# Attention stage: x and the weight units transposed by DMA, x's row statistics on ScalarE

## The edit

TensorE no longer transposes x (from tile 2 on) and the weight units. ScalarE and VectorE write the high and low half of the rows as they lie, and SyncE turns them with transposing DMAs. The row statistics of tiles from 2 on are a sum and a sum of squares on ScalarE, and GpSimd makes mean, variance, rstd and shift of them. x is loaded one tile further ahead than the weight unit. The ring of PSUM banks serves three jobs in place of five.

```diff
-W_JOB, Q_JOB, OT_JOB, X_JOB, WO_JOB = range(5)
+Q_JOB, OT_JOB, WO_JOB = range(3)
+TURNED = 2 * 16
 # sync
+            def load(t):
+                sp.wait_ge(w_x_done, t - 1)
+                sp.wait_ge(unit_in[t % 2], 16 * (t // 2))
+                load_unit(t, t % 2)
+                if t + 1 < TILES:
+                    sp.wait_ge(x_in[(t + 1) % 2], 16 * ((t + 1) // 2))
+                    load_x(t + 1, (t + 1) % 2)
+            def turn_weight(u):
+                sp.wait_ge(wT_hi, u + 1)
+                sp.dma_start_transpose(by_chunk(Fh[:, u * D:(u + 1) * D]), w_h).then_inc(w_turned, 16)
+                sp.wait_ge(wT_lo, u + 1)
+                sp.dma_start_transpose(by_chunk(Fl[:, u * D:(u + 1) * D]), w_l).then_inc(w_turned, 16)
+            def turn_x(t):
+                sp.wait_ge(q_ps, t)
+                sp.wait_ge(xT_hi, t + 1)
+                sp.dma_start_transpose(by_chunk(xTh[:]), x_h).then_inc(x_turned, 16)
+                sp.wait_ge(xT_lo, t + 1)
+                sp.dma_start_transpose(by_chunk(xTl[:]), x_l).then_inc(x_turned, 16)
+            for t in range(TILES):
+                if t + 3 < TILES:
+                    load(t + 3)
...
+                turn_weight(t)
+                if 0 < t < TILES - 2:
+                    turn_x(t + 2)
 # gpsimd
+            def row_mean(t, a):
+                pool.wait_ge(x_summed, t - 1)
+                nc.gpsimd.tensor_tensor(neg_mean[:, a, :], x_sum[:, a, :], K["minus_share"][:], ALU.mult).then_inc(negated, 1)
+            def row_rstd(t, a):
+                pool.wait_ge(squares_summed, t - 1)
+                nc.gpsimd.tensor_tensor(var[:, a, :], square_sum[:, a, :], K["share"][:], ALU.mult).then_inc(var_done, 1)
...
             def step(t, a, j):
-                if not isinstance(t, int) or t + 2 <= TILES:
-                    ln_rstd(t + 2, a)
+                norm = not isinstance(t, int) or t + 3 <= TILES
                 weight_divide(t + 1, 1 - a)
+                if norm:
+                    row_mean(t + 3, 1 - a)
                 pool.wait_ge(w_abs_done, t + 2)
+                if norm and not is_tile(t, 0):
+                    row_rstd(t + 3, 1 - a)
                 if past(t, 2):
                     residual(t - 2)
                 weight_round(t + 1, 1 - a)
 # scalar
+            def row_sum(t, a, j):
...
+                act.wait_ge(xT_lo, t - 1)
+                nc.scalar.activation(xn[:, a, :], tile(t), ACT.Copy, accum_out=x_sum[:, a, :]).then_inc(x_summed, 1)
+            def row_square(t, a):
+                act.wait_ge(negated, t + 1)
+                nc.scalar.activation(squares[:], xn[:, a, :], ACT.Square, bias=neg_mean[:, a, :],
+                                     accum_out=square_sum[:, a, :]).then_inc(squares_summed, 1)
+            def x_row_high(t, a):
+                act.wait_ge(xn_done, t + 1)
+                if not is_tile(t, 2):
+                    act.wait_ge(x_turned, TURNED * (t - 2))
+                nc.scalar.activation(x_h, xn[:, a, :], ACT.Copy, scale=X_SCALE).then_inc(xT_hi, 1)
+            def weight_high(u):
+                act.wait_ge(w_q_done, u + 1)
+                if not is_tile(u, 0):
+                    act.wait_ge(w_turned, TURNED * u)
+                nc.scalar.activation(w_h, w_q[:], ACT.Copy).then_inc(wT_hi, 1)
             # step, t > 0
-                    weight_high(t, slot(a, W_JOB))
+                    weight_high(t)
+                    if ahead(t, 2):
+                        x_row_high(t + 2, a)
+                    if norm:
+                        row_sum(t + 3, 1 - a, j + 1 + a)
+                    weight_abs(t + 1)
                     exp(t, 0)
-                    weight_abs(t + 1)
-                    if not isinstance(t, int) or t + 2 <= TILES:
-                        ln_apply(t + 2, a)
+                    if norm:
+                        row_square(t + 3, 1 - a)
                     q_high(t + 1, 1 - a, slot(a, Q_JOB))
                     o_high(t - 1, slot(a, OT_JOB))
...
-                if ahead(t, 2):
-                    x_high(t + 2, slot(a, X_JOB))
                 p_high(t, 0)
+                    if norm:
+                        row_apply(t + 3, 1 - a)
                 exp(t, 1)
 # vector, step
-                if stat:
-                    ln_stats(t + 2, a, j + 1)
...
-                if stat:
-                    ln_moments(t + 2, a)
...
                 if not first:
-                    weight_low(t, slot(a, W_JOB))
+                    weight_low(t)
                     sum_inverse(t - 1)
                     normalise(t - 1)
+                    if ahead(t, 2):
+                        x_row_low(t + 2, a)
                 q_low(t + 1, 1 - a, slot(a, Q_JOB))
 # tensor, step
                 score(t, a, 0, b)
-                pe.wait_ge(xT_lo, t + 2)
...
-                    weight_transpose(t, slot(a, W_JOB))
...
+                    pe.wait_ge(x_turned, TURNED * t)
                 project_q(slot(a, Q_JOB), range(0, GROUPS // 2))
...
                 score(t, a, 1, b)
-                if ahead(t, 2):
-                    pe.wait_ge(q_lo, t + 2)
-                    x_transpose(t + 2, a, slot(a, X_JOB))
                 p_transpose(t, 0)
...
+                    pe.wait_ge(q_lo, t + 2)
                     project_o(t - 1, slot(a, WO_JOB))
```

More of the change, by code:

```diff
@@ L124, in build @@
             gates=sb("gates", [P, 2]), eps=sb("eps", [P, 1]), neg_half=sb("neg_half", [P, 1]),
+            share=sb("share", [P, 1]), minus_share=sb("minus_share", [P, 1]),
         )
@@ L130, in slot @@
 def slot(parity, job):
-    return (5 * parity + job) % 2
-W_JOB, Q_JOB, OT_JOB, X_JOB, WO_JOB = range(5)
+    return (3 * parity + job) % 2
+Q_JOB, OT_JOB, WO_JOB = range(3)
+TURNED = 2 * 16
 def attention(nc, A, K, sem):
@@ L150, in attention @@
         Vh, Vl = (sb(n, [P, BATCH, 2, BLKS * SLOTS, VW], F16) for n in ("Vh", "Vl"))
-        keep, hide = sb("keep", [P, BATCH, KEYS]), sb("hide", [P, BATCH, KEYS])
         kept, kept_inv, none = (sb(n, [P, BATCH]) for n in ("kept", "kept_inv", "none"))
@@ L158, in attention @@
             ("stats", 6), ("moments", 2), ("var_eps", 1), ("neg_mean", 1), ("rstd", 1), ("shift", 1)))
-        xn = sb("xn", [P, 2, D])
+        x_sum, square_sum, var = (sb(n, [P, 2, 1]) for n in ("x_sum", "square_sum", "var"))
+        xn, squares = sb("xn", [P, 2, D]), sb("x_squares", [P, D], BF16)
         xTh, xTl = sb("xTh", [P, KC * P], F16), sb("xTl", [P, KC * P], F16)
+        (x_h, w_h), (x_l, w_l) = ((K[n][:, 0, :], K[n][:, 1, :]) for n in ("zTh", "zTl"))
         qTh, qTl = sb("qTh", [P, 2, GROUPS * P], F16), sb("qTl", [P, 2, GROUPS * P], F16)
@@ L164, in attention @@
         E = sb("E", [P, 2, PADDED])
+        keep, hide = (E[:, i, 0:BATCH * KEYS].rearrange("p (b k) -> p b k", b=BATCH) for i in range(2))
         PTh, PTl = sb("PTh", [P, 2, PADDED], F16), sb("PTl", [P, 2, PADDED], F16)
@@ L223, in attention @@
             sem(n) for n in ("stats_done", "moments_done", "eps_added", "negated", "rstd_done", "shift_done", "xn_done"))
+        x_summed, squares_summed, var_done = sem("x_summed"), sem("squares_summed"), sem("var_done")
         xT_ps, xT_hi, xT_lo = sem("xT_ps"), sem("xT_hi"), sem("xT_lo")
@@ L234, in attention @@
         wT_ps, wT_hi, wT_lo = sem("wT_ps"), sem("wT_hi"), sem("wT_lo")
+        w_turned, x_turned = sem("w_turned"), sem("x_turned")
         L = {n: sem("last_" + n) for n in ("steps", "abs", "ps", "hi", "lo")}
@@ L243, in tile @@
             return X[:, 0:D] if is_tile(t, TILES) else X[:, bass.ds(t * D, D)]
-        def job_dst(u, F, z):
-            return z[:, 0, :] if is_tile(u, Z_JOB) else F[:, bass.ds(u * D, D)]
         key_banks = [score_ps[:, 0, :], out_ps[:, 1, :]]
@@ L254, in _, with load_x @@
         def _(sp):
-            def load_x(j, a):
-                sp.dma_start(tile(2 * j + a), A["x"][bass.ds((2 * j + a) * P, P), :]).then_inc(x_in[a], 16)
+            def load_x(t, a):
+                sp.dma_start(tile(t), A["x"][bass.ds(t * P, P), :]).then_inc(x_in[a], 16)
             def load_unit(unit, a):
@@ L271, in _ @@
                 load_raw("q", at)
-            load_x(0, 1)
+            load_x(1, 1)
             load_unit(0, 0)
@@ L276, in _, with by_chunk @@
             load_raw("o")
[L280 to L291, removed]
+            sp.wait_ge(x_in[0], 16)
+            load_x(2, 0)
+            def load(t):
[5 more added lines that the diff above has]
+                    load_x(t + 1, (t + 1) % 2)
+            def by_chunk(ap):
+                return ap.rearrange("p (c n) -> p c n", n=P)
+            def turn_weight(u):
[9 more added lines that the diff above has]
+                sp.dma_start_transpose(by_chunk(xTl[:]), x_l).then_inc(x_turned, 16)
+            load(2)
+            for t in range(TILES):
+                if t + 3 < TILES:
+                    load(t + 3)
+                elif t + 3 == TILES:
+                    sp.wait_ge(w_x_done, TILES)
+                    load_unit(LAST_UNIT, 1)
```

(171 more changed lines are left out.)

## The program it belongs to

```python
# x: (2, 2048, 512), context: (2, 77, 512), 16 heads of 32
def xattn(H, T, mask):                 # H = layernorm(x)
    q = shape(H @ Wq) * 32 ** -0.5
    k, v = shape(T @ Wk), shape(T @ Wv)
    scores = einsum('bhqd,bhkd->bhqk', q, k) + ext(mask)
    out = einsum('bhqk,bhkd->bhqd', softmax(scores), v)
    return out @ Wo
def fp4_linear(x, w):                  # both quantised blockwise along the last dim
    return einsum('bsk,nk->bsn', fp4_quant_dequant(x), fp4_quant_dequant(w))
x = x + tanh(g_xattn) * xattn(layernorm(x), ctx, mask)
z = layernorm(x)
h = silu(fp4_linear(z, w_gate)) * fp4_linear(z, w_up)       # 1408 wide
x = x + tanh(g_ffn) * fp4_linear(h, w_down)
```

## The kernel as it stood

| | before |
|---|---|
| time, median of 3 runs | 1112.11 us (1112.02 to 1113.0) |
| time of the profiled execution | 1112.26 us |
| its span | 1110.4 us |
| PE (TensorE) busy | 1059.3 us, 95% |
| DVE (VectorE) busy | 915.5 us, 82% |
| ACT (ScalarE) busy | 486.6 us, 44% |
| POOL (GpSimd) busy | 456.0 us, 41% |
| PE busy, 200 to 350 us (attention) | 146.81 us |
| DVE, ACT, POOL busy, same stretch | 130.78, 92.97, 102.75 us |
| mean granted TensorE clock | 0.991 |

### One profiled run, no edit

One profiled execution on the slowest core, in us unless ns is written; L12 is line 12 of the kernel. 1 busy time (PEld: TensorE's weight loads), 2 busy tenths in 40 slices (PEclk: granted clock), 3 DMA queues, 4 the chain that ended last, 5 costly groups with the idle time before them and its releaser, 6 DMA issues.

```text
span 1110.4 us, 21818 instructions
## 1 busy us (share of the span) xinstructions
PE 1059.3 (95%) x7632; PEld 629.3 (57%) x7632; DVE 915.5 (82%) x1653; ACT 486.6 (44%) x837; POOL 456.0 (41%) x594
## 2 busy tenths in 40 slices
PE   3799999999999978899999999999999999999998
PEld 3777878787878743344444444444444444444444
DVE  6788888888888867888888878888888887888867
ACT  5456666666666634333333433333333343333221
POOL 4457676767676733223323322322332332233120
PEclk9899999999999999999999999999999999999999
DMA  6111111111111000322332232232223223223213
GB/s 207 40 41 55 40 54 41 53 42 55 49 45 42 25 1 19 62 64 45 62 63 54 45 71 64 45 71 64 45 60 63 57 45 71 64 45 71 64 37 81
DMA packets 144209, 61.68 MB, mean 56 GB/s; under 512 B 128283, under 2 KB 130587, under 8 KB 144181
## 3 DMA queue, kind: packets, MB, share of 16 engines
q1 hardware_dynamic: 143461, 61.22, 22.8%
q10 hardware_dynamic: 720, 0.09, 0.1%
HBM read 21.71 MB, written 8.39 MB: 27 GB/s over the span
## 4 chain that ended last, share of the span: by engine, by line
PE 59%; DVE 1%; ACT 1%; POOL 1%; issue 0%; DMA 0%; SPq 0%; ACTq 0%; POOLq 0%; DVEq 0%
PE down_ps L1527 20%; PE gate_ps L1504 19%; PE up_ps L1504 19%; PE late_ps L1544 1%; DMA hTl<-h_l 0%; DVE h_neg L1343 0%; ACT squares L1189 0%; ACT z L1195 0%; DVE z_x L1299 0%; DVE h_x L1337 0%; POOL f_rstd L1133 0%; ACT h_h L1224 0%; ACT row L1185 0%; DVE z_amax L1285 0%; SPq L1087 0%
## 5 line engine op out<-in xcount | busy, mean ns | idle before, releaser
L1146 POOL TENSOR_TENSOR h_q<-h_neg,h_nscale 128x768 f32<-128x768 f32 (+1 forms) x62 | 99.9, 1611 | 323.6 <-DVE h_neg L1343 323.6
L1504 PE MATMUL gate_ps<-Fh,zTh 128*128 128x512 f16 (+1 forms) x384 | 139.5, 363 | 3.5 <-ACT silu L1212 2.3
L1504 PE MATMUL up_ps<-Fh,zTh 128*128 128x512 f16 (+1 forms) x384 | 139.5, 363 | 2.3 <-DVE h L1320 2.3
L1504 PE MATMUL up_ps<-Fl,zTh 128*128 128x512 f16 (+1 forms) x384 | 139.5, 363 | 0.0
L1504 PE MATMUL gate_ps<-Fl,zTh 128*128 128x512 f16 (+1 forms) x384 | 139.4, 363 | 0.0
L1504 PE MATMUL up_ps<-Fh,zTl 128*128 128x512 f16 (+1 forms) x384 | 139.4, 363 | 0.0
L1504 PE MATMUL gate_ps<-Fh,zTl 128*128 128x512 f16 (+1 forms) x384 | 139.3, 363 | 0.0
L1320 DVE SCALAR_TENSOR_TENSOR h<-up_ps,silu 128x512 f32<-128x512 f32 (+1 forms) x96 | 62.0, 646 | 88.3 <-PE up_ps L1504 87.4
L1527 PE MATMUL down_ps<-Fh,hTh 128*128 128x512 f16 x341 | 129.9, 381 | 3.5 <-DMA hTl<-h_l 3.5
L1212 ACT ACTIVATE silu<-gate_ps 128x512 f32<-128x512 f32 (+1 forms) x96 | 53.5, 558 | 178.5 <-PE gate_ps L1504 178.4
L1527 PE MATMUL down_ps<-Fl,hTh 128*128 128x512 f16 x341 | 129.8, 381 | 0.0
(11 more groups left out here) (213 smaller groups left out, 2728.0 us busy)
## 6 DMA issues: line engine op xcount, KB each, us to landing
w_raw<-in_units SPq DMA_DIRECT2D x33, 256.0 KB, 2.8
X<-in_x SPq DMA_DIRECT2D x32, 256.0 KB, 2.7
out_x<-X SPq DMA_DIRECT2D x32, 256.0 KB, 2.3
X<-in_Wk SPq DMA_DIRECT2D x2, 512.0 KB, 8.3
X<-in_Wq SPq DMA_DIRECT2D x2, 512.0 KB, 9.6
X<-in_Wv SPq DMA_DIRECT2D x1, 1024.0 KB, 10.7
X<-in_Wo SPq DMA_DIRECT2D x1, 1024.0 KB, 11.0
hTh<-h_h SPq DMA_TRANSPOSE x34, 3.6
```

Source lines behind the costliest of these rows:

```text
L1146: nc.gpsimd.tensor_tensor(blocks(h_q[:, halves[i]]), blocks(h_neg[:, halves[i]]), block_scalars(h_nscale[:, half_blocks[i]], half_blocks[i ...
L1504: last = nc.tensor.matmul(dst[:, 0:width(c)].rearrange("p (u n) -> p u n", n=P), x[:, a, at], w[:, units + first:units + first + count, k, :],
```

## Expected

The prediction took attention as TensorE-bound, then limited by a ScalarE and GpSimd loop at 11.0 us, likelier 11.1. It added 1 us over some 28 tiles, end steps giving back about 2: 1112 - 1 = 1111 us, range 1102 to 1123.

## Timing with the edit

About level: a run takes 0.38% more time than it did.

The changed kernel took 1115.5 us (median of 6 runs, 1114.76 to 1117.24) against 1112.07 us of the kernel before (6 runs). The ratio is 1.0038, with a 95% interval of 1.0027 to 1.0049: slightly but clearly slower.

A forecast was written before the change was run, and what follows sets the result against it.

The forecast's parts named there:

- TensorE would go at about 9.9 us a tile without the transposes: Attention stage: with eight transposes fewer a tile, TensorE alone would need about 9.9 us instead of about 11.0.
- the groups of transposes that it names: TensorE, attention stage: 36 transposes of each kind cost 5.9 and 5.4 us busy, some 1.0 us a tile with the wait.
- its fast case: Attention stage: GpSimd's chain overlaps better than read, so TensorE's 9.9 us gives some 1085 us; held unlikely.
- a loop of ScalarE and GpSimd closes at 11.0 us: Attention steps: weight high to squares 3.7 us, to shift 1.4, residual to w_q 5.8, hand-over 0.1; 11.1 us likelier.
- a loss of 1 us: Attention stage: some 28 tiles, 11.07 us each before, at the likelier 11.1 us, add 1 us.
- The first two steps and the last two would give back about 2 us: Ends of the attention stage: less in the loop and fewer TensorE transposes there give back about 2 us.
- a cost of 1.25 us a transpose: Issuing queue: each of four transposing DMAs holds it about 1.25 us and lands in 2.4 us.
- x would land well ahead of its projection: Attention stage: the x transposed by DMA, landing in 2.4 us, arrives well before its projection.
- slow case: Attention stage: slower waits and contention make the loop 0.35 us longer a tile, giving about 1121 us.
- the likeliest case: Whole kernel: 1111 us; chances faster by over 0.2% 0.40, within 0.2% 0.27, slower 0.33.
- the expected 10.2: Upper end of the 9.9 to 10.2 us step forecast for the follow-up kernel with the residual moved.

The follow-up runs named there:

- The three kernels tried later: Changed kernel with the last load behind the transposes (1105.79 us), with the residual ahead of the next rstd (1101.3 us), and with both (1092.19 us).

## Afterwards

### Why the prediction was wrong

The main cause of the measured 0.38% loss is one wait at the wrong place of a queue. SyncE now issues both the loads and the transposing DMAs. In its pass for tile 29 it first waited until GpSimd had divided weight unit 31, to load the last weight unit into that unit's buffer, and only then issued the transposes of unit 29 and of x tile 31. The queue stood still from 356.5 to 372.6 us. ScalarE waited 6.6 us for the transposed unit and TensorE 8.4 us for the transposed x. The two timelines put the loss of the last steps at 12.3 us. With that load moved behind the transposes, and nothing else, the kernel took 1105.8 us, 0.47% under the kernel before, and the stretch from tile 29's second exp to the FFN was 33.3 us, as before the change, in place of 45.5.

TensorE's clock has a part in the 12.3 us. After its 8.4 us without work the granted clock was 0.50, the 1.2 GHz level, from 376 to 384 us. From tile 29's second exp to tile 31's the same 179 recorded matmuls kept TensorE busy 20.55 us, and 16.21 us with the load moved, where the clock stayed at 1.00. From tile 31's first exp to its second, where no engine waited for a DMA, it took 5.05 us at a clock of 0.66 and 4.20 us at 1.00. How much of the 4.3 us reached the time in all is not shown by itself; it came back together with the stall.

Point by point:

- **TensorE would go at about 9.9 us a tile without the transposes: some 0.2 us too low, and not reached.** Its busy time in 200 to 350 us fell from 146.8 to 138.5 us, which is from 10.84 to 10.07 us a step, but the step stayed at 10.9 us, so the freed time became idle time. The working was loose as well: the groups of transposes that it names come to 1.26 us a tile of busy time and 1.5 us with the wait, where it wrote 1.0. And 9.9 us over 28 tiles would give some 1079 us, not the 1085 us of its fast case.
- **Little of it would arrive, because a loop of ScalarE and GpSimd closes at 11.0 us or, likelier, 11.1: right in kind, 0.1 to 0.2 us too long.** In one step, from ScalarE's write of the weight unit's high half to the next such write, the links measured 3.60 + 1.44 + 5.72 + 0.11 = 10.87 us against the forecast 3.7 + 1.4 + 5.8 + 0.1. The step averaged 10.90 us (68.45 to 362.78 us, 27 steps) against 11.08 before, which saves 4.7 us where a loss of 1 us was forecast. With GpSimd's residual add (1.29 us) put ahead of rstd, so that it no longer stands between the squares and the next weight unit, the step fell to 10.37 us and the kernel to 1101.3 us. So the loop was the limit.
- **The first two steps and the last two would give back about 2 us: this step failed.** The first two did: by the first exp of tile 2 the changed kernel led by 2.6 us. The three kernels tried later led by 1.4, 1.4 and 3.0 us, so a part of this varies from one execution to the next. The last two steps cost 12.3 us. The forecast read them only as steps with fewer links in the loop. It had treated the issuing queue as a cost of 1.25 us a transpose and as latency, and put its waits in program order at nothing. The branch for the last load is part of the change, among the lines that the diff leaves out: it waits for a divide of the next step, while that step's weight unit and the query projection of tile 31 need the transposes behind it.
- **x would land well ahead of its projection: true in the steady steps, false once.** From issue to landing the transposes of x took 2.4 to 2.5 us in the median, also at the end of the stage; what was late was the issue. The forecast's slow case, a loop 0.35 us longer a tile from slower waits and contention, was not what happened: the step was 10.90 us.

The time of 1115.5 us lies inside the range of 1102 to 1123 us, but the likeliest case, 1111 us, was on the wrong side. That it came so near is partly luck, since two misses of opposite sign cancelled: up to tile 29's second exp the steady steps ran some 7 us better than forecast, and the first and last steps together some 12 us worse.

The loss falls in two of 32 steps. The busy share of the whole stage hardly tells it; the distance between equal instructions of successive tiles does.

### What to carry to other kernels

When a queue that only loaded ahead also takes transfers that somebody waits for, read every one of its waits in program order, the first and last iterations above all: a wait that was harmless at the end of a list of loads holds everything issued behind it. When an engine is relieved, write the loop through the others with start-to-start times; if it closes at the old step, the relief buys little until a link that the loop does not need, here the residual, is moved off it (0.5 us a step, 1.2% of the time). And where a stall leaves TensorE without work, look at the granted clock behind it: the stall's length is not its whole cost.

### What the runs showed of the hardware

A VectorE instruction of 128x32 took 0.12 us before and 0.79 and 0.93 us in two steps after, at the same shape and type. Timeline of the kernel before, VectorE and GpSimd's instruction beside it:

```profile
256.70 0.12 DVE L643 TENSOR_SCALAR w_out<-w_scale 128x32 f32<-128x32 f32 x1
256.56 0.19 POOL L305 TENSOR_TENSOR var_eps<-moments,eps 128x1 f32<-128x1 f32 x1 [1.04 <-DVE moments L614]
```

Timeline of the kernel after, VectorE, and GpSimd's instructions beside it:

```profile
260.73 0.79 DVE L742 TENSOR_SCALAR w_out<-w_scale 128x32 f32<-128x32 f32 x1
261.51 0.82 DVE L773 TENSOR_TENSOR PTl<-prob_ps,PTh 128x640 f16<-128x640 f32 x1
```

```profile
260.21 1.28 POOL L373 TENSOR_TENSOR w_x<-w_x,w_abs 128x512 f32<-128x512 f32 x1
261.57 1.06 POOL L377 TENSOR_TENSOR w_q<-w_x,w_out 128x512 f32<-128x512 f32 x1
```

The VectorE instruction ends at 261.52 us, where GpSimd's 128x512 instruction ends (261.49); a step earlier 250.65 and 250.61 us. Before the change it fell into a stretch in which GpSimd had only 128x1 instructions. This fits what the Trainium skill says in "SBUF — State Buffer", section "SBUF: two separate sides": VectorE in a 2-port mode and GpSimd take a shared pair of ports as an exclusive lock for a whole instruction, and the other one blocks. Which mode this instruction runs in no run here shows.

In the changed kernel this was not in the way, since VectorE still waited for ScalarE (7.8 us in 100). Once the residual was moved, VectorE was busy 97% of the time, and the instruction still took 0.79 us on average, 0.7 us more than before. That it is this wait which kept the step at 10.37 us, above the expected 10.2, is argued from the trace and was not tried.

Four transposing DMAs a step beside the loads raised the DMA engines' share from 0.15 to 0.41 (200 to 350 us); a transpose of an x half or of the low weight half landed in 2.4 to 2.6 us (median), one of the high weight half, issued right behind the loads, in 3.3 us, and a 256 KB load of x in 3.1 us against 2.6.
